# Gate and up projections from unscaled integer weights, scaled as each group's PSUM bank is taken out

### What is the reference?

```python
H = 512
I = 1792
G = 128
W[o, i] = q[o, i] * s[o, i // G]        # for gate, up and down
gate_score = silu(einsum('bsh,ih->bsi', x, Wg))
intermediate = gate_score * einsum('bsh,ih->bsi', x, Wu)
out = einsum('bsi,hi->bsh', intermediate, Wd)
```

### What was edited?

Gate and up take the integers as fp32r values, without scales and without a low part. GpSimd converts them. Each group of 128 inputs has its own start and stop in a bank: two matmuls (integers by high, integers by low) instead of three, so 32 in a step instead of 48. Banks 0 to 3 are used in turns by groups 0 and 1, then 2 and 3. ScalarE takes out groups 0 and 1 with the scale as its operand, VectorE takes out groups 2 and 3 with a multiply and an add, and GpSimd adds the two sums that result. SiLU and the product of gate and up then read SBUF. The scales are loaded once. The four row tiles of the down projection are interleaved with the groups, and the projection to dt stands in the middle of step 0. The integers of down have two buffers instead of three. The three passes of the down projection are unchanged.

```diff
+DOWN_AT = [(0, 3), (1, 1), (1, 2), (1, 3)]
...
-        gu_q, d_q = weights.raw[:].bitcast(I32), sb("f_d_q", [P, 3, D], I32)
+        gu_q, d_q = weights.raw[:].bitcast(I32), sb("f_d_q", [P, 2, D], I32)
         g, d_w = weights.stage, sb("f_d_w", [P, 3, D])
-        gu_hi, d_hi = weights.hi, sb("f_d_hi", [P, 2, D], F32R)
-        gu_lo, d_lo = weights.lo, sb("f_d_lo", [P, 2, D], F32R)
-        gated = sb("f_gated", [P, NB, SEQ])
+        gu_f, d_hi = weights.hi, sb("f_d_hi", [P, 2, D], F32R)
+        d_lo = sb("f_d_lo", [P, 2, D], F32R)
+        gu_s = sb("f_gu_s", [P, KI, 2, KD])
+        sum_a0 = sb("f_sum_a0", [P, 3, SEQ])
         inner1 = sb("f_inner1", [P, KI, SEQ])
...
-        gu_w = g[:].rearrange("p (b h) d -> p b (h d)", b=2)
+        sum_b = g
+        def sum_a(n, part):
+            if (n, part) == (1, 0):
+                return wdt[:].rearrange("p k h -> p (k h)")
+            return sum_a0[:, n + part, :]
+        def gated(m):
+            return inner1[:, 4 + m % 2, :] if m < TURN_STEP else dt[:, m % 2 * SEQ:(m % 2 + 1) * SEQ]
...
-        def pe_gate_up(pe, m):
-            pe.wait_ge(gu_lo_ready, m + 1)
+        def half_at(m, n): return 2 * m + n
...
+        def pe_group(pe, m, n, k):
+            h = half_at(m, n)
+            for part in range(2):
+                if k >= 2:
+                    pe.wait_ge(group_scaled, 4 * h + 2 * (k - 2) + part + 1)
+                elif h:
+                    pe.wait_ge(group_added, 4 * (h - 1) + 2 * k + part + 1)
+                at = slice((part * KD + k) * P, (part * KD + k + 1) * P)
+                c = slice(n * SEQ, (n + 1) * SEQ)
+                dst = ps[:, 2 * (k % 2) + part, :]
+                nc.tensor.matmul(dst, gu_f[:, m % 2, at], xn_hi[:, k, c], start=True, stop=False)
+                nc.tensor.matmul(dst, gu_f[:, m % 2, at], xn_lo[:, k, c], start=False, stop=True).then_inc(group_done, 1)
+        def pe_gate_up(pe, m, down=None):
+            pe.wait_ge(gu_f_ready, m + 1)
+            for n in range(NB):
+                for k in range(KD):
+                    pe_group(pe, m, n, k)
+                    if down is not None and (n, k) in DOWN_AT:
+                        pe_down_tile(pe, down, DOWN_AT.index((n, k)))
+                if m == 0 and n == 0:
+                    pe_dt_proj(pe)
+        def pe_down_tile(pe, i, t):
+            m, first = i % KI, 4 if i < KI else 0
+            if t == 0:
+                pe.wait_ge(d_lo_ready, i + 1)
+                pe.wait_ge(in_lo_ready, i + 1)
+                if i == 0:
+                    pe.wait_ge(v_ready, NB)
+                if i == KI:
+                    pe.wait_ge(group_added, 4 * half_at(KI, 0))
+            c = slice(t * P, (t + 1) * P)
+            mm = three_passes(nc, ps[:, first + t, :], in_hi[:, i % 2, c], in_lo[:, i % 2, c],
+                              d_hi[:, i % 2, :], d_lo[:, i % 2, :], m == 0, m == KI - 1)
+            if t == TB - 1:
+                mm.then_inc(down_done, 1)
         def pe_down(pe, i):
...
             for t in range(TB):
-                c = slice(t * P, (t + 1) * P)
-                mm = three_passes(nc, ps[:, first + t, :], in_hi[:, i % 2, c], in_lo[:, i % 2, c],
-                                  d_hi[:, i % 2, :], d_lo[:, i % 2, :], m == 0, m == KI - 1)
-            mm.then_inc(down_done, 1)
+                pe_down_tile(pe, i, t)
...
-        def act_gate_up(act, m):
-            act.wait_ge(gu_scaled, m + 1)
-            if m >= 2:
-                act.wait_ge(gate_up_done[NB - 1], m - 1)
-            nc.scalar.activation(gu_hi[:, m % 2, :], gu_w[:, m % 2, :], ACT.Copy).then_inc(gu_hi_ready, 1)
+        def act_group(act, m, n, k):
+            h = half_at(m, n)
+            for part in range(2):
+                act.wait_ge(group_done, 8 * h + 2 * k + part + 1)
+                if k == 0 and m:
+                    act.wait_ge(inner_ready[n], m)
+                if k == 1 and m:
+                    act.wait_ge(sum_ready, 2 * half_at(m - 1, n) + part + 1)
+                if k == 0 and n == 1 and m == 0:
+                    act.wait_ge(dt_proj, NB)
+                dst = sum_a(n, part) if k == 0 else sum_b[:, 2 * n + part, :]
+                nc.scalar.activation(dst, ps[:, 2 * (k % 2) + part, :], ACT.Copy,
+                                     scale=gu_s[:, m, part, k:k + 1]).then_inc(group_scaled, 1)
+        def act_silu(act, m, n):
+            act.wait_ge(sum_ready, 2 * half_at(m, n) + 1)
+            nc.scalar.activation(sum_a(n, 0), sum_a(n, 0), ACT.Silu).then_inc(silu_ready[n], 1)
...
-        def dve_scale_gate_up(dve, m):
-            dve.wait_ge(gu_loaded[m % 2], 32 * (m // 2 + 1))
-            nc.vector.tensor_tensor(gu_w[:, m % 2, :], gu_q[:, m % 2, :], gu_w[:, m % 2, :],
-                                    ALU.mult).then_inc(gu_scaled, 1)
+        def dve_groups(dve, m, n):
+            h = half_at(m, n)
+            for k in (2, 3):
+                for part in range(2):
+                    dst = sum_a(n, part) if k == 2 else sum_b[:, 2 * n + part, :]
+                    dve.wait_ge(group_done, 8 * h + 2 * k + part + 1)
+                    dve.wait_ge(group_scaled, 4 * h + 2 * (k - 2) + part + 1)
+                    nc.vector.scalar_tensor_tensor(dst, ps[:, 2 * (k % 2) + part, :], gu_s[:, m, part, k:k + 1], dst,
+                                                   ALU.mult, ALU.add).then_inc(group_added, 1)
+        def dve_inner(dve, m, n):
+            dve.wait_ge(silu_ready[n], m + 1)
+            dve.wait_ge(sum_ready, 2 * half_at(m, n) + 2)
+            if n == 0 and m >= 2:
+                dve.wait_ge(in_lo_ready, m - 1)
+            if n == 1 and m in (4, 5):
+                dve.wait_ge(in_lo_ready, m + 1)
+            nc.vector.tensor_tensor(gated(m) if n == 0 else inner1[:, m, :], sum_a(n, 0), sum_a(n, 1),
+                                    ALU.mult).then_inc(inner_ready[n], 1)
         def dve_scale_down(dve, i):
             dve.wait_ge(d_loaded[i % 3], 32 * (i // 3 + 1))
-            nc.vector.tensor_tensor(d_w[:, i % 3, :], d_q[:, i % 3, :], d_w[:, i % 3, :],
+            nc.vector.tensor_tensor(d_w[:, i % 3, :], d_q[:, i % 2, :], d_w[:, i % 3, :],
                                     ALU.mult).then_inc(d_scaled, 1)
...
-                    sp.wait_ge(gu_lo_ready, m - 1)
+                    sp.wait_ge(gu_f_ready, m - 1)
                 sp.dma_start(gu_q[:, m % 2, :], a["gu_q"][m]).then_inc(gu_loaded[m % 2], 16)
-                sp.dma_start(gu_w[:, m % 2, :], a["gu_s"][m:m + 1, :].to_broadcast((P, GU))
-                             ).then_inc(gu_loaded[m % 2], 16)
             def load_down(i):
                 if i >= 3:
                     sp.wait_ge(d_lo_ready, i - 2)
+                if i >= 2:
+                    sp.wait_ge(d_scaled, i - 1)
                 m = i % KI
-                sp.dma_start(d_q[:, i % 3, :], a["d_q"][m]).then_inc(d_loaded[i % 3], 16)
+                sp.dma_start(d_q[:, i % 2, :], a["d_q"][m]).then_inc(d_loaded[i % 3], 16)
...
             pe_gate_up(pe, 0)
...
             for m in range(1, KI):
                 if m == TURN_STEP:
-                    for n in range(NB):
-                        pe.wait_ge(inner_ready[n], m)
+                    pe.wait_ge(group_added, 4 * half_at(m, 0))
...
-                pe_gate_up(pe, m)
-                pe_down(pe, m - 1)
+                pe_gate_up(pe, m, m - 1)
...
-                if t == 5:
-                    act_gate_up(act, 0)
-            act_gate_up(act, 1)
-            act_down(act, 0)
             act.wait_ge(loaded, 64)
             nc.scalar.activation(aexp[:], alog[:], ACT.Exp).then_inc(aexp_ready, 1)
+            act.wait_ge(scales_loaded, 16)
             for m in range(KI):
-                if m and m + 1 < KI:
-                    act_gate_up(act, m + 1)
+                act_group(act, m, 0, 0)
+                act_group(act, m, 0, 1)
                 if m:
-                    act_down(act, m)
-                for n in range(NB):
-                    act.wait_ge(gate_up_done[n], m + 1)
-                    if m:
-                        act.wait_ge(in_lo_ready if n == 0 else inner_ready[1], m)
-                    nc.scalar.activation(gated[:, n, :], ps[:, 2 * n, :], ACT.Silu).then_inc(silu_ready[n], 1)
-                    if n == 0:
-                        act_in(act, m)
+                    act_silu(act, m - 1, 1)
+                act_group(act, m, 1, 0)
+                act_silu(act, m, 0)
+                act_group(act, m, 1, 1)
+                act_in(act, m)
+                act_down(act, m)
...
-            dve_scale_gate_up(dve, 1)
             dve_scale_down(dve, 0)
+            dve.wait_ge(scales_loaded, 16)
             for m in range(KI):
                 if m in (1, 3):
                     dve_log_terms(link, m // 2)
                 if m == TURN_STEP:
                     dve_group()
-                for n in range(NB):
-                    dve.wait_ge(silu_ready[n], m + 1)
```

(102 more changed lines are left out.)

### Where does the old version spend its time?

How to read it: one execution, slowest core, us unless ns; L and a number is a source line. 1 busy time by engine, 2 the same in 40 slices (tenths; PEclk the granted TensorE clock), 3 DMA queues, 4 the chain that set the end, 5 groups by cost and what they waited for, 6 DMA issues and landing times.

```text
span 2167.1 us, 36905 instructions
## 1 busy us (share of the span) xinstructions
PE 2055.4 (95%) x11218; PEld 1653.7 (76%) x11218; DVE 1525.6 (70%) x2891; ACT 1414.7 (65%) x2824; POOL 1134.5 (52%) x767
## 2 busy tenths in 40 slices
PE   6989499998999999999999999999999999999986
PEld 5565277886778888888878888888888788888875
DVE  4353866225577877778777878777787778787776
ACT  3131344223577877778778778777787787787774
POOL 2323142214356656566556565565566565665655
PEclk9999789999999999999999999999999999999998
DMA  7212333324333333333333333242334333332333
GB/s 269 82 54 81 118 111 126 128 78 152 119 116 110 121 97 132 102 122 115 117 111 116 117 111 116 92 135 97 124 103 130 111 114 118 108 117 95 135 109 117
DMA packets 115710, 250.79 MB, mean 116 GB/s; under 512 B 23728, under 2 KB 24752, under 8 KB 114608
## 3 DMA queue, kind: packets, MB, share of 16 engines
q1 hardware_dynamic: 111664, 235.65, 32.4%
q0 software_dynamic: 3840, 12.59, 1.9%
HBM read 235.34 MB, written 12.85 MB: 115 GB/s over the span
## 4 chain that ended last, share of the span: by engine, by line
PE 70%; issue 2%; DVE 1%; ACT 1%; DMA 0%; DVEq 0%; SPq 0%; ACTq 0%
PE s_ps L70 12%; PE s_ps L72 12%; PE s_ps L71 12%; PE s_ps L1422 5%; PE s_ps_o L72 5%; PE s_ps_o L70 5%; PE s_ps_o L71 5%; PE s_ps L1392 5%; PE s_ps L1430 4%; PE s_ps L1384 3%; PE s_ps L1412 1%; PE s_ps L1370 1%; DMA s_wo_raw<-in_w_out 0%; ACT s_lm L1502 0%; DVE s_yoff L1704 0%
## 5 line engine op out<-in xcount | busy, mean ns | idle before, releaser
L1804 POOL TENSOR_TENSOR w_lo<-w_raw,w_hi 128x1024 fp32r<-128x1024 f32 x142 | 339.9, 2398 | 567.2 <-ACT w_hi L1484 567.2
L70 PE MATMUL s_ps<-h_hi,w_hi 128*128 128x512 f32 x1152 | 464.1, 403 | 9.1 <-DVE s_hid L1653 6.0
L72 PE MATMUL s_ps<-h_hi,w_lo 128*128 128x512 f32 x1152 | 451.4, 392 | 0.0
L71 PE MATMUL s_ps<-h_lo,w_hi 128*128 128x512 f32 x1152 | 450.5, 391 | 0.0
L1648 DVE SCALAR_TENSOR_TENSOR s_cv<-s_ps,s_par,s_cv 128x511 f32<-128x511 f32 (+2 forms) x480 | 356.1, 745 | 19.5 <-ACT s_cv L1527 13.7
L1821 POOL TENSOR_TENSOR s_lm<-s_lm,s_cbt 128x512 f32<-128x512 f32 x256 | 326.1, 1296 | 12.5 <-ACT s_lm L1509 12.5
L1502 ACT ACTIVATE s_lm<-s_rows,s_steps 128x128 f32<-128x128 f32 x1024 | 312.4, 390 | 2.5 <-PE s_ps L1422 2.5
L1527 ACT ACTIVATE s_cv<-s_ps,s_par 128x512 f32<-128x512 f32 x160 | 124.6, 779 | 240.5 <-PE s_ps L72 223.7
L70 PEld LDWEIGHTS s_ps<-h_hi,w_hi 128*128 128x128 f32 x1152 | 217.8, 189 | 54.4 <-DVE s_hid L1653 6.8
L72 PEld LDWEIGHTS s_ps<-h_hi,w_lo 128*128 128x128 f32 x1152 | 217.3, 189 | 47.3
L71 PEld LDWEIGHTS s_ps<-h_lo,w_hi 128*128 128x128 f32 x1152 | 218.3, 189 | 40.8
(11 more groups left out here) (231 smaller groups left out, 4068.2 us busy)
## 6 DMA issues: line engine op xcount, KB each, us to landing
w_raw<-in_w_in SPq DMA_DIRECT2D x144, 512.0 KB, 3.2
s_rows<-acs_dram SPq DMA_DIRECT2D x256, 256.0 KB, 4.4
s_wo_raw<-in_w_out SPq DMA_DIRECT2D x128, 256.0 KB, 3.6
w_raw<-in_gu_q SPq DMA_DIRECT2D x14, 512.0 KB, 3.3
g_stage<-in_gu_s SPq DMA_DIRECT2D x14, 512.0 KB, 4.6
f_d_q<-in_d_q SPq DMA_DIRECT2D x28, 256.0 KB, 4.0
f_d_w<-in_d_s SPq DMA_DIRECT2D x28, 256.0 KB, 4.5
table<-xn SPq DMA_DIRECT2D x16, 256.0 KB, 8.2
```

The costliest lines, as they stand in the source:

```text
L70: nc.tensor.matmul(dst, l_hi, r_hi, start=start, stop=False)
L71: nc.tensor.matmul(dst, l_hi, r_lo, start=False, stop=False)
L72: return nc.tensor.matmul(dst, l_lo, r_hi, start=False, stop=stop)
L1804: nc.gpsimd.tensor_tensor(w_lo[:, slot, :], w_raw[:, slot, :], w_hi[:, slot, :].bitcast(F32), ALU.subtract).then_inc(w_lo_ready, 1)
```

### What were the times without the change?

| what | value |
|---|---|
| median of three runs | 2163.92 us |
| the profiled execution's own time | 2168.89 us |
| its span in the profile | 2167.1 us |
| PE, DVE, ACT, POOL busy over the span | 95%, 70%, 65%, 52% |
| first gate or up matmul starts | 282.1 us |
| last gate or up matmul of the high by low and low by high passes starts | 483.5 us |
| last down matmul starts | 534.5 us |

### Faster or slower?

New time over old: 0.9961, so close to no change.

The kernel after takes 2157.9 us (median of 9 runs, 2152.11 to 2160.86); the kernel before, timed beside it, 2164.7 us (9 runs). The ratio is 0.9961 with a 95% interval of 0.9947 to 0.9975. It is faster by 0.4% by the ratio; the medians differ by 6.8 us. 2170 us was predicted. The profiled spans are 2156.8 and 2167.1 us.

The account below looks back on a forecast made before the run. The prediction took TensorE to bound the feed-forward stage, with steps 1 to 4 becoming VectorE's after the change. Its terms, -22 - 3 + 27 + 1 + 3, summed to +6 us, for a forecast of 2170 us, range 2146 to 2194 us.

Parts of the forecast that it names:

- -22 - 3 + 27 + 1 + 3 = +6 us: Whole kernel: late steps -22, step 0 -3, steps 1 to 4 +27, step 6 +1, down steps at the end +3 us.
- TensorE bound the stage, and 60 matmuls in a step took 13.6 us: Feed-forward before the change: TensorE always busy, matmuls 0.227 us each, so 13.6 us for a step of 60.
- Late steps of 10.9 us: Eight late feed-forward steps: 44 matmuls need 10.0 us, little slack, so 10.9 us each; 2.7 us less per step, 22 us.
- the 8.8 us assumed: VectorE's work per step after the change: eight banks at about 0.745 us and four operations of 0.69 us.
- the prediction's rival: Late steps also wait on bank hand-offs and VectorE slowed beside GpSimd: 12.3 us each, about 2181 us; no separate chance given.
- Steps 1 to 4 longer by 27 us: Feed-forward steps 1 to 4 become VectorE's, with 34 us of softplus chain no longer hidden: 81 us against 54.
- Step 0 shorter by 3 us: First feed-forward step: gains 3 us.
- Step 6 and the down steps, +1 and +3 us: Step 6's transposes with empty banks cost 1 us more; the down steps at the end, with two integer buffers, 3 us.

### Why was the prediction wrong?

The main cause of the measured outcome, 2164.7 to 2157.9 us, is not in the feed-forward. It is the place of the mixer's loop in VectorE's instruction stream. The loop has seven iterations, and at each of the six back edges (the jump from its last instruction to its first) VectorE stands for some microseconds. The new feed-forward has 236 more VectorE instructions ahead of the loop, and with the loop there the stand is 3.4 us on average instead of 4.2 us. With 20 idle instructions more, which put the loop's first instruction 256 places behind that of the kernel before, the kernel after took 2162.3 us; with 236 idle instructions in the kernel before, and all three passes kept, that took 2159.35 us. The place is worth 0.26% in the kernel before (ratio 0.9974) and 0.33% in the kernel after (0.9994 against 0.9961), 5.6 and 7.1 us. Of eight kernels profiled, the four with the loop at the old place have one transfer of instructions of 8192 bytes more at every back edge (5 against 4). What is left for the feed-forward itself is 1 to 3 us, and no run here separates that from nothing: with VectorE's loop at the old place its ratio is 0.9994, with an interval of 0.9983 to 1.0005, and the stage takes 280.4 to 281.1 us with the new feed-forward against 279.2 to 281.3 us with the old.

- **The step that failed: "-22 - 3 + 27 + 1 + 3 = +6 us" as a sum over the whole kernel.** It took the unchanged mixer as costing the same and had no term for it. In the two profiles the mixer is 13.2 us shorter (1629.1 to 1615.9 us): 0.8 us on average at each of six back edges, 5.3 us for two iterations of the kernel before in which TensorE's clock fell to the lower of its two levels (1.2 of 2.4 GHz) behind the longer stand (199.4 and 201.1 us against 197.6 in its shortest), and about 3 us elsewhere, 2.7 of them behind the last back edge, where the eight kernels take 273.1 to 277.2 us without an order by place. At the back edges TensorE waits 5.3 us in all for VectorE's first operation before, and 1.0 us after. That the clock fell because of the stand was not isolated: over eight profiles it fell behind 6 of 24 back edges with the loop at the old place, and behind 1 of 24 at the new one, where VectorE had stood 4.76 us.
- **TensorE bound the stage, and 60 matmuls in a step took 13.6 us.** Right: steps of 14.0 us.
- **Late steps of 10.9 us.** Nearly right: 11.2 us mostly, 16.4 us saved in steps 7 to 12 (16.2 predicted for six steps). What bounds these steps was not isolated. VectorE's operations grew from the 8.8 us assumed: eight banks at 0.74 us, the scaling at 1.76, the product of the second half at 1.47, that of the first at 0.69 and the remainder at 1.00 us. It is busy for 60.5 us of the six steps' 67, or 10.1 us a step, and for the rest it mostly waits for what ScalarE hands over. So the prediction's rival, the hand-off of banks together with VectorE slowed beside GpSimd, was at work at a smaller size than its 12.3 us a step. The Trainium skill ("SBUF — State Buffer", section "SBUF: two separate sides") says that VectorE and GpSimd share a pair of ports under an exclusive lock, which a VectorE operation with two SBUF inputs also takes against a GpSimd operation that reads SBUF. The trace agrees: the scaling, which reads two SBUF tensors, went from 687 to 1757 ns beside GpSimd's additions; the first half's product, which also reads two but falls where GpSimd does nothing, took 692 ns; and taking out a bank, with PSUM as one source, took 0.74 us beside GpSimd and without it.
- **Steps 1 to 4 longer by 27 us.** Right in kind, too large: 20.5 us. The softplus chain's first piece took 7.0 us and not 10.0, most likely because GpSimd left it alone: it did nothing between 305 and 311 us, while the chain ran, and was busy for 3.9 of the 10 us in the kernel before. With the chain's correction cut to one column the steps lost 12.7 us for 14.3 us less VectorE work; the same cut in the kernel before changed nothing. A term that the prediction did not have is TensorE's clock: its mean over these steps was 0.82, and 1.00 before, as it fell to the lower level in waits of 3.7 to 6.1 us. In step 1 the matmuls at that level ended at 310.3 us and TensorE then still waited 2.1 us for VectorE; for the other steps the cost was not isolated.
- **Step 0 shorter by 3 us.** 0.6 us; 2.5 us came ahead of it instead, most likely since the weights' scaling and splitting no longer stand in the queues there, a term that the prediction lacked.
- **Step 6 and the down steps, +1 and +3 us.** Steps 5 and 6 together gained 1.0 us (1.7 predicted), and the end lost 1.1 us with step 13 in it (0.3 predicted).

For the stage alone the terms give +6 us against +1.1 us in the profiles.

### What carries over to other kernels?

Removing matmuls pays only while another engine has room: here 224 of them, 51 us at their spacing, became 16.4 us in the late steps and were given back in steps 1 to 4, where VectorE was already nearly full behind TensorE (18.4 us of 20). Before believing a change of half a per cent, look for it in the stretch that was changed; if the gain stands in a loop whose code is the same, add idle instructions ahead of the loop in the old kernel and see whether it gains as much. This kernel gained 5.6 us from that alone.

### What did the runs show of the hardware?

- Slots count an engine's instructions in the compiled program. In eight kernels VectorE, with a loop of 495 instructions, stands 4.1 to 4.2 us on average at the back edge (the jump from the loop's last instruction to its first) with the loop's first instruction at slot 746 or 1002 (234 modulo 256), and 3.3 to 3.5 us with it at slot 982 (214 modulo 256). No other slots were tried, so the period is not shown. Moving ScalarE's loop of 528 by 85 slots had no measurable effect. The Trainium skill ("Runtime: NRT & Kernel Launch", section "Instruction fetch mechanics") says that engines fetch instructions in blocks of 256 and that a taken branch to a block outside the two that are held waits for a fetch. The trace agrees in part: instruction transfers, of 16384 bytes on one queue and 8192 on another, stand at every back edge, with 5 of the smaller ones at slots 746 and 1002 and 4 at slot 982. No run here shows which of them VectorE waited for.
- The same VectorE operation (scaling 128x512 integers by 128x512 scales) takes 0.69 us in the late steps of the kernel before and 1.76 us beside GpSimd's additions, and GpSimd's 128x512 addition takes 1.49 us there against 1.30 us for GpSimd's 128x512 product in the mixer.
